# Two batches time-reversed, and two batches in one weight tile of the triangular inverse

**Profile.** The page is one execution under the profiler, slowest core; times in us unless marked ns, Lnnn a source line. Parts: engine busy times, 40 slices in busy tenths (PEclk is TensorE's granted clock), DMA queues, the critical chain, the costliest instruction groups (busy, mean ns, idle before and its releaser), DMA issues. The chain is left out here.

```text
span 6112.9 us, 92718 instructions
## 1 busy us (share of the span) xinstructions
PE 5887.2 (96%) x33208; PEld 4267.3 (70%) x33208; DVE 4404.6 (72%) x7563; ACT 3050.3 (50%) x5133; POOL 1806.4 (30%) x1636
## 2 busy tenths in 40 slices
PE   5699999999999999999999999999999999899999
PEld 2477777777777777777777777777777777544444
DVE  7788888888888888888888888888888888311110
ACT  2455555555555555555555555555555555301101
POOL 2233333333333333333333333333333333100000
PEclk8899999999999999999999999999999999899999
DMA  2101111111011111111011111110101111231221
GB/s 83 38 22 35 29 35 29 35 28 34 26 32 29 35 28 31 33 28 34 26 33 28 35 28 35 28 35 27 31 27 35 29 28 28 69 106 62 80 78 47
DMA packets 183711, 236.04 MB, mean 39 GB/s; under 512 B 25048, under 2 KB 128088, under 8 KB 179168
## 3 DMA queue, kind: packets, MB, share of 16 engines
q1 hardware_dynamic: 111072, 188.22, 10.3%
q10 hardware_dynamic: 72192, 41.95, 2.2%
HBM read 183.75 MB, written 46.38 MB: 38 GB/s over the span
## 5 line engine op out<-in xcount | busy, mean ns | idle before, releaser
L632 PE MATMUL bank<-xT,weights 128*128 128x512 f32 x4096 | 2160.1, 615 | 29.6 <-PEq L153 29.6
L1264 POOL TENSOR_TENSOR KR<-KR,decay_u 128x256 f32<-128x256 f32 x896 | 910.4, 1016 | 3048.9 <-PE bank L658 3048.9
L896 DVE SCALAR_TENSOR_TENSOR conv<-pre,taps,conv 128x512 f32<-128x512 f32 x1152 | 1082.0, 948 | 18.0 <-ACT conv L1104 8.9
L911 DVE TENSOR_TENSOR KQ<-KQ,decay_u 128x512 f32<-128x512 f32 x896 | 695.3, 776 | 497.1 <-PE bank L658 496.7
L658 PEld LDWEIGHTS bank<-KQ,KR 128*128 128x128 f32 x7168 | 905.8, 191 | 188.5 <-issue 181.4
L658 PE MATMUL bank<-KQ,KR 128*128 128x128 f32 x7168 | 962.5, 277 | 4.3 <-DVE KQ L911 3.2
L931 DVE COPY_PREDICATED all_pairs<-level_mask,bank 128x512 f32<-128x512 int32 x896 | 795.0, 887 | 0.0
L632 PEld LDWEIGHTS bank<-xT,weights 128*128 128x128 f32 x4096 | 663.3, 192 | 184.0 <-issue 161.2
L1149 ACT ACTIVATE T_inv<-bank 128x256 fp32r<-128x256 f32 x640 | 250.0, 391 | 956.7 <-PE bank L700 956.7
L681 PEld LDWEIGHTS bank<-T_inv,pairs 128*128 128x128 f32 x3072 | 464.9, 192 | 366.8 <-issue 333.1
L681 PE MATMUL bank<-T_inv,pairs 128*128 128x64 f32 x3072 | 713.9, 358 | 0.7 <-DVE T_inv L947 0.5
(11 more groups left out here) (160 smaller groups left out, 8701.9 us busy)
## 6 DMA issues: line engine op xcount, KB each, us to landing
decay_u<-decay_scratch SPq DMA_DIRECT2D x128, 510.0 KB
beta_u<-beta_scratch SPq DMA_DIRECT2D x128, 256.0 KB
y_scratch<-y_rn ACTq DMA_DIRECT2D x128, 256.0 KB, 2.3
y_in<-y_scratch SPq DMA_DIRECT2D x32, 1024.0 KB, 4.8
xt<-in_L_attn_hidden_states SPq DMA_DIRECT2D x8, 1024.0 KB, 5.2
x_in<-in_L_attn_hidden_states SPq DMA_DIRECT2D x32, 256.0 KB, 5.0
out<-o_out ACTq DMA_DIRECT2D x32, 256.0 KB, 2.0
w<-in_L_ffn_W SPq DMA_DIRECT2D x8, 704.0 KB, 5.0
```

The costliest lines, as they stand in the source:

```text
L632: last = nc.tensor.matmul(bank[w % 2][:], weights[par][:, w, k, :], xT[:, k, u % J * UC:(u % J + 1) * UC], start=k == 0, stop=k == KC - 1)
L896: nc.vector.scalar_tensor_tensor(conv[:, w], pre[:, w, :, t:t + P], taps[par][:, w, t:t + 1], conv[:, w], ALU.mult, ALU.add).then_inc(step ...
L911: nc.vector.tensor_tensor(second_halves, second_halves, pair[:, :, 0:1].unsqueeze(1).to_broadcast([P, 2, blocks, 1 << l]), ALU.mult).then_ ...
L1264: nc.gpsimd.tensor_tensor(first_halves, first_halves, second.to_broadcast([P, UC >> (l + 1), 1 << l]), ALU.mult).then_inc(keys_scaled.sem, 1)
```

**Starting point.**

- measured time, median: 6108.75 us
- the profiled execution: time, span: 6114.65 us, 6112.9 us
- TensorE matmuls: 5887.2 us busy (96%), 33208 matmuls
- TensorE weight loads: 4267.3 us (70%), 33208 loads, 191 to 193 ns each in the large groups
- VectorE: 4404.6 us (72%), 7563 instructions
- ScalarE: 3050.3 us (50%), 5133 instructions
- GpSimd: 1806.4 us (30%), 1636 instructions

**Reference program.**

```python
def step(S, inp):
    qt, kt, vt, gt, bt = inp
    S = S * jnp.exp(gt)[..., None]
    err = jnp.einsum('bhk,bhkv->bhv', kt, S)
    delta = bt[..., None] * (vt - err)
    S = S + kt[..., None] * delta[:, :, None, :]
    ot = jnp.einsum('bhk,bhkv->bhv', qt, S)
    return (S, ot)
...
q = _l2norm(q) * SCALE          # after a convolution of 4 taps and silu, as k and v
k = _l2norm(k)
g_eff = -jnp.exp(A_log)[:, None] * jax.nn.softplus(g_grouped + dt_bias.reshape(H, NG))
beta = jax.nn.sigmoid(hidden_states @ Wb)
_, o = jax.lax.scan(step, S0, (tm(q), tm(k), tm(v), tm(g_eff), tm(beta)))   # S0 = 0
```

**Modification.** Batches 2 and 3 of a unit are held in reversed order of time on the partitions of the key, value and output-pair products (the reversal is made by reading operands backwards). What were the first halves of a block for batches 0 and 1 are then the second halves for batches 2 and 3, so that one tile of 128 columns holds batch r in one set of halves and batch r + 2 in the other. The tile of pairs of a level and ZI so have two groups of 128 columns in place of four, and the Z and X products of a level take two matmuls with 128 columns each in place of four with 64. The T_inv products stay four. The operations that keep pairs on VectorE, and some others, are done once for each two batches. ZI has one buffer for all levels. In the first stage ScalarE writes the decay products into a tile of their own, with the pairs' second factors of batches 2 and 3 turned, and this tile is stored.

```diff
-    pairs = sb("pairs", [P, LEVELS, UC], F32R)
+    pairs_first = sb("pairs_first", [P, UC], F32R)
+    pairs = sb("pairs", [P, LEVELS - 1, UC // 2], F32R)
...
-    ZI = sb("ZI", [P, LEVELS - 1, UC], F32R)
+    ZI = sb("ZI", [P, UC // 2], F32R)
...
+            def turn_decays(j):
+                act.wait_ge(products_ready, j * LEVELS + LEVELS)
                 act.wait_ge(scratch_stored, j * 32 + 32)
+                nc.scalar.activation(decay_turned[:], decay[:], ACT.Copy).then_inc(decay_copied, 1)
+                act.wait_ge(decay_copied, j + 1)
+                for l in range(1, LEVELS):
...
+                    last = nc.scalar.activation(seconds[0], seconds[1][:, :, ::-1], ACT.Copy)
+                last.then_inc(turned_ready, 1)
...
+    COUPLES = B // 2
+    def in_order(ap, i):
+        return ap if i < COUPLES else ap[:, ::-1]
+    def first_sides(tile, l, r):
+        size = 1 << l
+        ap = tile[:]
+        return bass.AP(tensor=ap.tensor, offset=ap.offset + r * P,
+                       ap=[list(ap.ap[0]), [COUPLES * P + size, 2], [2 * size, P // (2 * size)], [1, size]])
+    def second_sides(tile, l, r):
+        size = 1 << l
+        ap = tile[:]
+        return bass.AP(tensor=ap.tensor, offset=ap.offset + r * P + size,
+                       ap=[list(ap.ap[0]), [COUPLES * P - size, 2], [2 * size, P // (2 * size)], [1, size]])
...
             def level(l):
                 for i in range(B):
-                    last = nc.tensor.matmul(to[:, :, i], KR[:, cols(i)], halves(KQ[:, :, cols(i)], l, 1),
-                                            start=True, stop=True)
+                    second = halves(KQ[:, :, cols(i)], l, 1)
+                    last = nc.tensor.matmul(to[:, :, i], KR[:, cols(i)],
+                                            second if i < COUPLES else second[:, :, ::-1, ::-1], start=True, stop=True)
...
             def inverse_z(l):
-                for i in range(B):
-                    last = nc.tensor.matmul(bank[5][:, half_cols(i)], pairs[:, l, cols(i)], halves(T_inv[:, cols(i)], l, 0),
-                                            start=True, stop=True)
+                for r in range(COUPLES):
+                    to = bank[5][:, cols(r)].rearrange("p (m two s) -> p two m s", two=2, s=1 << l)
+                    last = nc.tensor.matmul(to, pairs[:, l - 1, cols(r)], first_sides(T_inv, l, r), start=True, stop=True)
...
             def inverse_xt(l):
                 if l < LEVELS - 1:
                     for i in range(B):
                         last = nc.tensor.matmul(bank[5][:, half_cols(i)], X[b % 2][:, cols(i)],
-                                                halves(ZI[:, l - 1, cols(i)], l, 0), start=True, stop=True)
+                                                halves(ZI[:, cols(i % COUPLES)], l, i // COUPLES), start=True, stop=True)
-                for i in range(B):
-                    last = nc.tensor.matmul(bank[2][:, half_cols(i)], ZI[:, l - 1, cols(i)],
-                                            halves(X[b % 2][:, cols(i)], l, 1), start=True, stop=True)
+                for r in range(COUPLES):
+                    to = bank[2][:, 0:UC // 2].rearrange("p (turned r c) -> p r turned c", turned=2, r=COUPLES)[:, r]
+                    last = nc.tensor.matmul(to, ZI[:, cols(r)], second_sides(X[b % 2], l, r), start=True, stop=True)
...
             def keep_pairs(l):
-                nc.vector.copy_predicated(halves(all_pairs[:], l, 1),
-                                          mask.bitcast(I32).unsqueeze(1).to_broadcast([P, 2, UC >> (l + 1), 1 << l]), src)
+                for turned in range(2):
+                    at = slice(turned * (UC // 2), (turned + 1) * (UC // 2))
+                    nc.vector.copy_predicated(halves(all_pairs[:, :, at], l, 1 - turned),
+                                              mask[:, turned].bitcast(I32).unsqueeze(1)
+                                              .to_broadcast([P, 2, UC >> (l + 2), 1 << l]), src[:, :, turned])
...
-                nc.vector.scalar_tensor_tensor(halves(pairs[:, l], l, 1), src[:, 0], 1.0 / GRAIN, mask, ALU.mult,
-                                               ALU.mult).then_inc(pairs_ready.sem, 1)
+                for turned in range(2):
+                    to = pairs_first[:, turned * (UC // 2):(turned + 1) * (UC // 2)] if l == 0 else pairs[:, l - 1]
+                    last = nc.vector.scalar_tensor_tensor(halves(to, l, 1 - turned), src[:, 0, turned], 1.0 / GRAIN,
+                                                          mask[:, turned], ALU.mult, ALU.mult)
+                last.then_inc(pairs_ready.sem, 1)
...
             def add_identity_to_z(l):
-                nc.vector.tensor_tensor(halves(ZI[:, l - 1], l, 0),
-                                        bank[5][:, 0:UC // 2].rearrange("p (m s) -> p m s", s=1 << l),
-                                        halves(ident_each[:], l, 0), ALU.add).then_inc(zi_ready.sem, 1)
+                if l >= 2:
+                    wait(dve, x_done, b, l - 1)
+                nc.vector.tensor_tensor(ZI[:], bank[5][:, 0:UC // 2], ident_each[:, 0:UC // 2],
+                                        ALU.add).then_inc(zi_ready.sem, 1)
...
-                nc.vector.tensor_tensor(KR[:], k_hat, beta_u[:], ALU.mult)
+                nc.vector.tensor_tensor(KR[:, 0:UC // 2], k_hat[:, 0:UC // 2], beta_u[:, 0:UC // 2], ALU.mult)
+                nc.vector.tensor_tensor(turned_batches(KR[:]), turned_batches(k_hat)[:, :, ::-1],
+                                        turned_batches(beta_u[:])[:, :, ::-1], ALU.mult)
...
-                nc.scalar.activation(KQ_scan[:], KQ[:], ACT.Copy).then_inc(scan_ready.sem, 1)
+                nc.scalar.activation(KQ_scan[:, 0, 0:UC // 2], KQ[:, 0, 0:UC // 2], ACT.Copy)
+                nc.scalar.activation(turned_batches(KQ_scan[:, 0]), turned_batches(KQ[:, 0])[:, :, ::-1], ACT.Copy)
+                nc.scalar.activation(KQ_scan[:, 1], KQ[:, 1], ACT.Copy).then_inc(scan_ready.sem, 1)
```

More of the change, by code:

```diff
@@ L182, in attention @@
         decay = sb0("decay", [P, PC])
+        decay_turned = sb0("decay_turned", [P, PC])
         consts_loaded = sem0("consts_loaded")
@@ L205, in attention @@
         scratch_stored = sem0("scratch_stored")
+        decay_copied = sem0("decay_copied")
+        turned_ready = sem0("turned_ready")
         NCONST = 5 + NG
@@ L230, in store @@
                              b_out[:]).then_inc(scratch_stored, 16)
-                sp.wait_ge(products_ready, j * LEVELS + LEVELS)
+                sp.wait_ge(turned_ready, j + 1)
                 sp.dma_start(decay_scratch.rearrange("h g j c -> (h g) j c")[:, bass.ds(j, 1), :]
-                             .rearrange("h a c -> h (a c)"), decay[:]).then_inc(scratch_stored, 16)
+                             .rearrange("h a c -> h (a c)"), decay_turned[:]).then_inc(scratch_stored, 16)
             with sp.Fori(0, J // 2 - 1) as jj:
@@ L264, in _ @@
             nc.gpsimd.tensor_scalar(all_pairs[:, 0].rearrange("p (b t) -> p b t", b=B), each, -1.0, None, ALU.mult)
[L265 to L268, removed]
+            nc.gpsimd.tensor_scalar(pairs_first[:].rearrange("p (b t) -> p b t", b=B), each, 0.0, None, ALU.mult)
             for l in range(LEVELS):
                 half, blocks = 1 << l, P >> (l + 1)
[L272 to L279, removed]
+                for turned in range(2):
+                    m = level_mask[:, l, turned * (UC // 4):(turned + 1) * (UC // 4)] \
+                        .rearrange("p (b m s) -> p b m s", b=B // 2, m=blocks)
+                    nc.gpsimd.affine_select(out=m, in_=m, compare_op=ALU.is_ge, fill=0.0, base=-half * turned,
+                                            pattern=[[0, B // 2], [-2 * half, blocks], [0, half]],
+                                            channel_multiplier=1).then_inc(pool_steps, 1)
+                    pool.wait_ge(pool_steps, 4 + 4 * l + 2 * turned)
+                    nc.gpsimd.affine_select(out=m, in_=m, compare_op=ALU.is_ge, fill=0.0, base=half * turned + half - 1,
+                                            pattern=[[0, B // 2], [2 * half, blocks], [0, half]],
+                                            channel_multiplier=-1).then_inc(pool_steps, 1)
             with pool.Fori(0, J) as j:
@@ L389, in decays @@
                 act.wait_ge(softplus_ready, j + 1)
-                act.wait_ge(scratch_stored, j * 32 + 32)
-                nc.scalar.activation(decay[:, 0:UC], softplus[:], ACT.Exp, scale=rate_col[:, 0:1]).then_inc(decay_ready, 1)
+                if not isinstance(j, int) or j > 0:
+                    act.wait_ge(turned_ready, j)
+                nc.scalar.activation(decay[:, 0:UC], softplus[:], ACT.Exp, scale=rate_col[:, 0:1]).then_inc(decay_ready, 1)
+            def turn_decays(j):
+                act.wait_ge(products_ready, j * LEVELS + LEVELS)
+                act.wait_ge(scratch_stored, j * 32 + 32)
```

(58 more changed lines are left out.)

**Outcome.** New time over old: 0.9726, so faster.

The kernel after takes 5942.94 us (median of four runs, 5939.43 to 5946.23), against 6108.66 us before: a ratio of 0.9726, 95% interval 0.9709 to 0.9742. It is 166 us faster.

The account below looks back on a forecast made before the run. TensorE was taken to set the pace, with VectorE setting some levels. Six groups save 1.3 us a unit, less 0.6 for splits, leaving 0.7 to 0.8, about 95 us; first stage loses perhaps 10: 6015 us, range 5890 to 6130.

Parts of the forecast that it names:

- more columns cost nothing and a weight load about 0.11 us: Z and X groups on TensorE: columns free, 0.11 us per matmul and load pair, 2.6 us a unit saved.
- part of the gain turns into waits for VectorE's Z plus identity: Levels around 3018 to 3031 us, where VectorE is as full as TensorE: a shorter TensorE only waits there.
- How much is lost there: Of 12 groups, about four lose their gain and two become later waits; six save 1.3 us, less 0.6.
- the splits: VectorE splits 14 pair operations and one of the keys; 5 to 8 lengthen the path by 0.5 to 0.7 us.
- The stretch: Between 3018 and 3031 us VectorE is busy 12.8 of 13.0 us; levels around it counted as set by VectorE.
- a split costs VectorE about 0.1 us: Fixed part of a VectorE operation about 0.14 us, taken as 0.1 for overlap: 1.5 us a unit for all 15.
- the first stage loses about 10 us: First stage, where ScalarE now also copies the decay products: perhaps 10 us lost.
- The way to the other side: VectorE paces most of the loop, splits add 2.1 us against 1.5 saved: about 6180 us; chance of slower 0.17.

**Why the prediction was right.**

It forecast 6015 us, a gain of about 94 us, and the gain was 166: direction right, size a little over half. The main cause of the gain is that TensorE issues 24 matmuls and 24 weight loads of a unit less. In the traces that takes 2.35 us off a unit, 301 us in 128 units. Of these 1.07 us a unit, 137 us, turn into waits for VectorE, and the first stage takes 12: that leaves 152 of the 166 us. With the merged matmuls issued again as two each, and all else of the change kept, the kernel took 6252.1 us, 309 more. That difference is not TensorE's work alone: taking the merge back brought up a collision between VectorE and GpSimd, which makes up about 100 us of it (last point of the list).

- **That more columns cost nothing and a weight load about 0.11 us.** Right. A group of X products went from 0.63 to 0.44 us, a Z group up to its successor from 0.76 to 0.57. Twelve groups save 2.35 us a unit; 2.6 was forecast. The Trainium skill, "TensorE: Matmul & The Clock Gate", section "LDWEIGHTS (loading the stationary operand)", puts a load at its number of columns divided by 1.2, in ns, which is 107 ns for 128 columns; the trace agrees, with (0.52 - 0.19) / 3 = 0.11 us from load to load in the kernel before.
- **That part of the gain turns into waits for VectorE's Z plus identity.** Right in kind and in place. The waits rose from 0.57 to 1.64 us a unit, at levels 3 and 5 (0.46 and 1.24 us in most units, where the kernel before had 0.67 at level 5 alone). With three convolution taps cut to 8 columns, the kernel after gained 111 us and the kernel before only 42. A small slip in reading: of TensorE's 38.6 us of idle time before that product in the kernel before, 37.8 were for Z.
- **How much is lost there.** This term was mis-sized, and it is the step that made the forecast low. I let six of twelve groups lose their gain (1.3 us a unit) and took 0.6 off for the splits: 1.9 us lost of 2.6, which left 0.7 to 0.8. In the trace the waits took 1.07 of 2.35 us, splits included, and a unit became 1.40 us shorter. The stretch was not set by VectorE alone: between its Z plus identity of level 3 and that of level 5 VectorE itself had waited 1.35 us for TensorE's products, and after the change 0.48. So the stretch became 0.33 us shorter (9.76 to 9.43 us), splits and all, and a shorter TensorE does not lose all that it saves there.
- **That a split costs VectorE about 0.1 us.** Too high. At the levels where it is short a predicated copy in two took 0.76 us instead of 0.71 to 0.73, a masked product 0.48 instead of 0.42; over the whole loop the 15 splits put alone on the kernel before added about 0.8 us a unit, 0.05 each. In the kernel after VectorE's busy time of a unit did not grow at all: it is 32.2 us in both, as the unchanged convolution steps fell from 952 to 844 ns on average. Why they fell was not tested.
- **That the first stage loses about 10 us.** Right: the loop's first diagonal product comes 11.9 us later. The wait that grew there is that of VectorE's reciprocal of the beta, 23.7 us in all, for the store of the turned decay products, where each of three chunks looked at before had 0.7 to 0.84. No run tested it apart. The 6015 us contain this loss only with the upper end of the gain of a unit: 128 times 0.8 less 10 is 92 us.
- **The way to the other side, that the splits set the pace.** It did not come so, but the splits can be dearer than their length. Put alone on the kernel before they cost 132 us (6239.4 us). They shift VectorE so that a copy of 0.17 us meets GpSimd's key scaling and takes 0.52 on average; TensorE's wait reaches 1.2 us and its granted clock falls to half for a few us, with 39 of the loop's 96 windows of 50 us under 0.99. With the copy moved out of the way, in both kernels, the splits cost 32 us. With the merge undone the same long copy is there (528 ns, 36 windows), and that kernel's 145 us over the kernel before are the 132 of the splits and 13 of the first stage. In the kernel after the copy starts 0.50 us behind the scaling, near its end, and keeps 165 ns; the mean clock of the loop's windows is 0.999. That the merge also shifted the meeting away was not foreseen, and it is luck: it is worth about 100 us, as an estimate from these runs.

Open is how the 1.07 us of new waits divides between the shorter TensorE and the splits in the kernel after: a kernel with the merge and without the splits was not run. Open, too, is why waits of 1.24 us did not lower the clock in the kernel after, where most units have one, when waits of 1.23 us did with the splits alone.

**What to carry to other kernels.**

Small matmuls that are paced by their weight loads are worth merging even where it costs other engines some operations: here 0.11 us for each load that goes, whether the product behind it has 64 or 128 columns. Price the saving by the pitch from load to load, and then ask, at each stretch in which another engine is full, which part of it comes back as a wait. And when a change shifts two engines against each other, look in the trace for short operations that grew several times over, and for the granted clock behind the waits, before blaming the length of the operations that were added. A kernel with one part of a change taken back can run into such a meeting by itself, so compare its short operations and its clock too, before the difference is put down to that part.

**What the runs showed that was not expected.**

- A copy of 24 elements per partition on VectorE, 165 ns on average in the kernel before, took 521 ns where it started just behind a GpSimd multiplication, and ended with it. The Trainium skill, "SBUF — State Buffer", section "Who interferes with whom", says that a copy in a two-port mode and a GpSimd operation exclude each other and that the one that starts second is blocked until the first is done. The trace agrees, if this copy runs in such a mode, which it does not show: with the splits the copy went from 3024.05 to 3024.66 us beside 3024.00 to 3024.63. Started 0.07 us ahead of GpSimd, as in the kernel before, it kept its 0.17 us.
- One wait of TensorE of 1.23 us, in a loop in which it is busy 97% of the time, was followed by about 3.5 us at 1.2 GHz; four transposes of the values then took 1.11 us instead of 0.66. This did not follow every such wait: the kernel after has one of 1.24 us in most units, and its granted clock stayed at 0.99 or more in every window of 50 us from 300 to 5000 us.
- Additions to the kernel need not add up: the 132 us of the splits on the kernel before came for the most part with one alignment in time, and moving one copy by one place took 84 us off that kernel and put 15 us on the unsplit one.
